# A two-layer graph network with experts: routing by sets of tiles inside the node update, edge tables inside the edge blocks, destinations as bytes

### What is the reference?

```python
x = x + relu(segment_sum(w[:, None] * (_layernorm(x) @ weight)[src], dst))       # layer 0, edges
x = x + moe_top1(_layernorm(x), gate_w, gate_b, w1, b1, w2, b2)                  # 8 experts, capacity
h = _layernorm(x)
m = relu(concat(h[src], h[dst], edge_attr) @ eW1 + eb1) @ eW2 + eb2              # layer 1, edges
x = x + _layer_norm(h + mlp(concat(h, segment_sum(m, dst))), ln_gamma, ln_beta)
x = x + moe_top2(_layer_norm(x), Wr, br, W1, b1, W2, b2)                         # 8 experts, gelu
```

### Which lines change?

The block of the table is gone: its parts for VectorE, ScalarE and TensorE are called at the head of the edge block, with semaphores between the engines where the barrier stood, and its scratch moves from `SCR` to `XTRA`. `node_update0`, `route0` and `experts0` become one block, `update0`. Its tile pipeline is unrolled, reads the sums without a copy by GpSimd, and normalizes on ScalarE instead of VectorE. Routing is done for the sets of tiles 0 to 9, 10 to 19 and 20 to 24 within the pipeline. Semaphores of the phase are cleared at the end of GpSimd's work in `project` and after the second edge stage; the block that adjusted the keys ahead of the second table moves to the head of `project`. The destinations of the second edge stage are read as their low bytes and compared with the low bytes of the nodes. At the very end `combine` waits once a group for both of its loads.

```diff
-            with nc.Block() as block:
-                build_table(block, weights=True)
             with nc.Block() as block:
                 edge_sum0(block, chunk)
...
             @block.gpsimd
             def _(pool):
-
+                pool.wait_ge(t_src, 1)
                 for n in range(TPG * CHUNK):
...
             @block.vector
             def _(dve):
+                table_vector(dve, weights=True)
...
             @block.tensor
             def _(pe):
+                table_tensor(pe, weights=True)
+                pe.wait_ge(t_w, 1)
+                pe.wait_ge(t_read, 1)
...
+        SETS = [range(0, 10), range(10, 20), range(20, NT)]
...
+                for g, tiles in enumerate(SETS):
+                    pool.wait_ge(c_pos, g + 1)
+                    for t in tiles:
+                        nc.gpsimd.indirect_dma_start(
+                            out=BUF0, out_offset=bass.IndirectOffsetOnAxis(ap=to1[:, t:t + 1].bitcast(u32), axis=0),
+                            in_=HN[:, t, :], in_offset=None).then_inc(r_done, 16)
+                experts0_gpsimd(pool)
...
+                every_tile(pe, (turn_sums, 6), (product, 5), (turn_norm, 1), (logits, 0), (rank, 0))
+                experts0_tensor(pe)
...
+                def rank(n, slot, use):
+                    for g, tiles in enumerate(SETS):
+                        if n == (min(tiles[-1] + 4, NT - 1)):
+                            w = len(tiles) * E
+                            pe.wait_ge(c_mem, g + 1)
+                            if g:
+                                pe.wait_ge(c_pos, g)
+                            nc.tensor.matmul(BANKS[7][:, 0:w], upto[:], OH1[:, tiles[0]:tiles[-1] + 1, :].rearrange("p t e -> p (t e)"), start=True, stop=False)
...
+                def members(n, slot, use):
+                    for g, tiles in enumerate(SETS):
+                        if n == tiles[-1]:
...
+                            for t in range(1, k + 1):
+                                st(nc.vector.tensor_tensor(before0[t], before0[t - 1], OH1[:, a + t - 1, :], ALU.add))
+                                st.wait()
+                            dve.sem_inc(c_mem, 1)
+
+                def positions(n, slot, use):
+                    for g, tiles in enumerate(SETS):
+                        if n == min(tiles[-1] + 5, NT - 1):
...
+                every_tile(dve, (update, 5), (invert, 3), (shift, 3), (gather_stats, 5), (aggregate, 4), (read_logits, 0), (members, 0), (positions, 0))
...
+                for s in earlier:
+                    pool.sem_clear(s)
...
-        f_dst = XTRA[0:WIN, 0:UN * GE].bitcast(i32).rearrange("p (k n) -> p k n", n=GE)
+        f_dst = XTRA[0:WIN, 0:UN * GE // 4].bitcast(u8).rearrange("p (k n) -> p k n", n=GE)
...
-                    sp.dma_start(f_dst[:, slot, :], io["dst_row"][ds(group * GE, GE)].partition_broadcast(WIN)).then_inc(f_in[slot], 16)
+                    sp.dma_start(f_dst[:, slot, :], io["dst_low"][ds(group * GE, GE)].partition_broadcast(WIN)).then_inc(f_in[slot], 16)
...
             with nc.Block() as block:
-                build_table(block, weights=False)
-            with nc.Block() as block:
                 edge_sum1(block, chunk)
             with nc.Block() as block:
-                clear(block, table_sems + f_sems)
+                clear(block, table_sems + f_sems + projected)
```

More of the change, by code:

```diff
@@ L327, in build @@
         end_phase()
[L330 to L337, removed]
+        t_in, t_rows, t_base, t_wide, t_sum, t_st, t_src, t_w, t_places, t_read = (
+            sem("t_" + n) for n in ("in_group", "rows", "base", "base_wide", "sums", "st", "sources", "weights", "places", "read"))
+        table_sems = [t_in, t_rows, t_base, t_wide, t_sum, t_st, t_src, t_w, t_places, t_read]
+        scratch = lambda k, width=CHUNK: XTRA[:, 512 + k * CHUNK:512 + k * CHUNK + width]
+        rel, outside = scratch(0, TPG * CHUNK), scratch(TPG, TPG * CHUNK)
+        in_group, past_end = scratch(8)[0:GROUPS, :], scratch(9)[0:GROUPS, :]
+        base_f, above_i = scratch(10)[0:1, :], scratch(11)[0:1, :].bitcast(i32)
+        base_wide, in_block = scratch(12), scratch(13)
+        in_block_i = scratch(9).bitcast(i32)
         by_item = lambda row: row.rearrange("p (j t) -> p j t", t=TPG)
@@ L343, in load_chunks @@
                                   skip_runtime_bounds_check_because="counted up to MAXCHUNKS")
[L345 to L350, removed]
-            size = P if weights else WIN
[L354 to L357, removed]
-                st.wait()
[L359 to L363, removed]
+        part_i, part_f = XTRA[:, 2046:2047].bitcast(i32), XTRA[:, 2047:2048]
@@ new lines, in build, with table_vector @@
+        node_low = scratch(TPG)[0:WIN, :].bitcast(i32)
+        def table_vector(dve, weights):
+            size = P if weights else WIN
+            st = Steps(dve, t_st)
+            st(nc.vector.tensor_scalar(past_end, iota[0:GROUPS, 0:CHUNK], ends[:, 0:1], None, ALU.is_ge))
+            st.wait()
+            nc.vector.scalar_tensor_tensor(in_group, iota[0:GROUPS, 0:CHUNK], starts[:, 0:1], past_end,
+                                           ALU.is_ge, ALU.subtract).then_inc(t_in, 1)
+            dve.wait_ge(t_rows, 1)
+            st(nc.vector.scalar_tensor_tensor(base_f, iota[0:1, 0:CHUNK], float(WIN), BANKS[1][0:1, 0:CHUNK], ALU.mult, ALU.add))
+            st(nc.vector.tensor_copy(group_of[:], BANKS[0][0:1, 0:CHUNK]))
+            st.wait()
+            st(nc.vector.tensor_scalar(base_f, base_f, float(NODES), None, ALU.min))
+            st.wait()
+            dve.sem_inc(t_base, 1)
+            st(nc.vector.tensor_copy(base_of[:], base_f))
+            st(nc.vector.tensor_scalar(above_i, base_f, float(WIN), None, ALU.add))
+            st.wait()
+            dve.sem_inc(t_places, 1)
+            st(nc.vector.tensor_scalar(blk_of[:, 0::2], above_i, size.bit_length() - 1, None, ALU.arith_shift_right))
+            st(nc.vector.tensor_scalar(blk_of[:, 1::2], base_of[:], size.bit_length() - 1, None, ALU.arith_shift_right))
+            dve.wait_ge(t_wide, 1)
+            st(nc.vector.tensor_copy(base_wide, BANKS[5][:, 0:CHUNK]))
+            st(nc.vector.tensor_scalar(node_items[:], BANKS[5][0:WIN, 0:CHUNK], part[0:WIN, 0:1], None, ALU.add))
+            st.wait()
+            if not weights:
+                st(nc.vector.tensor_copy(node_low, node_items[:]))
+                st.wait()
+                st(nc.vector.tensor_scalar(node_low, node_low, 255, None, ALU.bitwise_and))
@@ L370, in _ @@
+                st(nc.vector.tensor_scalar(part_i, part_i, WIN - 1, None, ALU.bitwise_and))
                 st.wait()
[L371 to L374, removed]
@@ L400, in _ @@
[L400 to L424, removed]
@@ new lines, in table_vector @@
+            st.wait()
+            st(nc.vector.scalar_tensor_tensor(outside, rel, -float(WIN - 1), rel, ALU.add, ALU.mult))
+            st.wait()
+            st(nc.vector.tensor_scalar(outside, outside, 0.0, 1024.0, ALU.is_gt, ALU.mult))
+            st.wait()
+            st(nc.vector.tensor_tensor(by_item(key_items[:]), by_tile(6), by_item(outside), ALU.add))
+            for t, by in ((ends, -CHUNK), (starts, -CHUNK), (base, WIN * CHUNK)):
+                st(nc.vector.tensor_scalar(t[:], t[:], float(by), None, ALU.add))
@@ new lines, in table_vector, with table_scalar, table_tensor, pick @@
+            st.wait()
+            dve.sem_inc(t_read, 1)
+        def table_scalar(act, weights):
+            act.wait_ge(t_sum, 1)
+            nc.scalar.activation(by_item(src_items[:]), by_tile(2), ACT.Copy).then_inc(t_src, 1)
+            if weights:
+                act.wait_ge(t_sum, 3)
+                nc.scalar.activation(by_item(w_items[:]), by_tile(4), ACT.Copy).then_inc(t_w, 1)
+                act.wait_ge(t_w, 1)
+        def table_tensor(pe, weights):
+            def pick(bank, rows):
+                for t in range(TPG):
+                    m = nc.tensor.matmul(BANKS[bank][:, t * CHUNK:(t + 1) * CHUNK], rows[:, t * P:(t + 1) * P], in_group, start=True, stop=True)
+                return m
+            pe.wait_ge(t_in, 1)
+            nc.tensor.matmul(BANKS[1][0:1, 0:CHUNK], base[:, 0:1], in_group, start=True, stop=True)
+            nc.tensor.matmul(BANKS[0][0:1, 0:CHUNK], group_id[:, 0:1], in_group, start=True, stop=True).then_inc(t_rows, 1)
+            pick(2, e_src).then_inc(t_sum, 1)
+            pe.wait_ge(t_base, 1)
+            nc.tensor.matmul(BANKS[5][:, 0:CHUNK], ones_row[:], base_f, start=True, stop=True).then_inc(t_wide, 1)
+            pick(3, e_dst)
+            pick(6, e_mod).then_inc(t_sum, 1)
+            if weights:
+                pick(4, e_wt).then_inc(t_sum, 1)
@@ L451, in build @@
         rows_in1 = sems("rows1_in", R1 // 2)
-        b_scaled, b_S, b_pe, b_acc = (sem(n) for n in ("b_scaled", "b_onehot", "b_summed", "b_acc"))
+        b_scaled, b_S, b_pe, b_acc = (phase_sem(n) for n in ("b_scaled", "b_onehot", "b_summed", "b_acc"))
```

(275 more changed lines are left out.)

351 lines of the change are left out of this document (74 added, 277 removed).

### What does the profiler show before the change?

How to read it: one execution, slowest core, us unless ns; L and a number is a source line. 1 busy time by engine, 2 the same in 40 slices (tenths; PEclk the granted TensorE clock), 3 DMA queues, 4 the chain that set the end, 5 groups by cost and what they waited for, 6 DMA issues and landing times. The chain is left out here.

```text
span 2223.2 us, 28618 instructions
## 1 busy us (share of the span) xinstructions
PE 1917.8 (86%) x5862; PEld 968.7 (44%) x5863; DVE 1088.0 (49%) x2308; ACT 674.4 (30%) x1153; POOL 1097.5 (49%) x1158
## 2 busy tenths in 40 slices
PE   1889999999764999798799999999978998499992
PEld 1333333333452666543333333333335555366672
DVE  6223332232360000196588888888863665434445
ACT  1333333333441222132233333333332212122220
POOL 1777777777523000152576666666631456612221
PEclk9965555555776999899799999999989999699996
DMA  4333333333434666187799999999967663122225
GB/s 133 102 101 102 101 102 101 101 101 102 144 111 162 252 255 243 69 287 278 210 265 262 260 261 263 260 262 266 265 190 194 152 153 84 39 65 65 63 60 187
DMA packets 185755, 371.03 MB, mean 167 GB/s; under 512 B 38603, under 2 KB 89631, under 8 KB 185303
## 3 DMA queue, kind: packets, MB, share of 16 engines
q0 software_dynamic: 63488, 188.31, 29.9%
q1 hardware_dynamic: 121848, 181.35, 27.4%
q10 hardware_dynamic: 351, 0.64, 0.1%
HBM read 267.23 MB, written 76.74 MB: 155 GB/s over the span
## 5 line engine op out<-in xcount | busy, mean ns | idle before, releaser
L520 PE MATMUL banks<-SCR 128*128 128x257 f32 x832 | 490.2, 696 | 51.7 <-ACT SCR L485 37.9
L1119 POOL DMA_INDIRECT SCR<-src_proj,src_items x416 | 396.7, 954 | 216.2 <-DVE SCR L1177 91.9
L474 POOL DMA_INDIRECT SCR<-h_rows,src_items x416 | 409.6, 985 | 172.9 <-ACT SCR L485 76.4
L1200 PE MATMUL banks<-SCR 128*128 128x512 f32 x832 | 387.2, 608 | 15.6 <-DVE SCR L1164 14.0
L520 PEld LDWEIGHTS banks<-SCR 128*128 128x128 f32 x832 | 202.6, 303 | 339.2 <-ACT SCR L485 339.2
L1149 ACT ACTIVATE SCR<-SCR 128x1024 f32<-128x1024 f32 x208 | 219.9, 1057 | 364.9 <-DVE SCR L1177 364.9
L485 ACT ACTIVATE SCR<-SCR,w_items 128x256 f32<-128x256 f32 x416 | 211.6, 509 | 329.0 <-DMA SCR<-h_rows,src_items 326.8
L510 DVE TENSOR_TENSOR BIG<-BIG,banks 64x257 f32 x208 | 87.6, 421 | 363.3 <-PE banks L520 360.1
L1177 DVE TENSOR_TENSOR SCR<-SCR,banks 128x1024 f32<-128x1024 f32 x208 | 253.6, 1219 | 16.1 <-DMA SCR<-src_proj,src_items 6.8
L1200 PEld LDWEIGHTS banks<-SCR 128*128 128x128 f32 x832 | 150.4, 191 | 250.2 <-issue 178.4
L1211 PE MATMUL banks<-SCR,zeros 128*64 128x512 f32 x832 | 201.4, 605 | 0.0
(11 more groups left out here) (281 smaller groups left out, 2053.8 us busy)
## 6 DMA issues: line engine op xcount, KB each, us to landing
expert_in<-zeros SPq DMA_DIRECT2D x61, 512.0 KB, 11.1
BIG<-in_L_ffn_w SPq DMA_DIRECT2D x16, 1024.0 KB, 8.6
SCR<-in_attr_t SPq DMA_DIRECT2D x104, 128.0 KB, 4.2
XTRA<-in_dst_row SPq DMA_DIRECT2D x104, 128.0 KB, 4.7
SCR<-dst_proj SPq DMA_DIRECT2D x104, 128.0 KB, 5.6
BIG<-zeros SPq DMA_DIRECT2D x25, 512.0 KB, 4.1
XTRA<-BIG SPq DMA_DIRECT2D x92, 128.0 KB, 4.8
BIG<-in_L_ffn_W SPq DMA_DIRECT2D x16, 512.0 KB, 6.0
```

The source lines that it names most:

```text
L474: nc.gpsimd.indirect_dma_start(out=rows0[:, n % R0, :], out_offset=None, in_=H0, in_offset=bass.IndirectOffsetOnAxis(ap=src_items[:, n:n + ...
L520: mm = nc.tensor.matmul(BANKS[slot][:, 0:257], S0[:, slot, t * P:(t + 1) * P], msg0[:, (slot * TPG + t) % NMSG, :], start=t == 0, stop=t = ...
L1119: nc.gpsimd.indirect_dma_start(out=f_rows[:, n % R1, :], out_offset=None, in_=PROJ, in_offset=bass.IndirectOffsetOnAxis(ap=src_items[:, n: ...
L1200: mm = nc.tensor.matmul(BANKS[t], f_cat[:, slot, t * P:(t + 1) * P], f_rhs[:, slot, :], start=True, stop=True)
```

### How fast was the old version?

| | before |
|---|---|
| time, median of 3 (lowest to highest) | 2230.24 us (2227.31 to 2234.09) |
| profiled execution: time, span | 2225.28 us, 2223.2 us |
| busy share PE, DVE, ACT, POOL | 86%, 49%, 30%, 49% |
| gathers of layer 0 (L474, POOL), 416 | 409.6 us busy, mean 985 ns |
| gathers of layer 1 (L1119, POOL), 416 | 396.7 us busy, mean 954 ns |
| edge products and sums of layer 1 (L1200, L1211, PE) | 387.2 and 201.4 us busy; 15.6 and 0.0 us idle before them |

### Faster or slower?

New time over old: 0.9868, so faster.

The changed kernel takes 2200.15 us (median of 4; 2198.2 to 2206.58) against 2230.88 us of the kernel before in the same runs: a ratio of 0.9868, 95% interval 0.9842 to 0.9893, 30.7 us less. The profiled execution took 2201.08 us with a span of 2199.0 us.

What follows compares the result with a forecast made beforehand. The prediction saw a chain of stages with their bounds unchanged inside, layer 0's edge sums bound by GpSimd's gathers; joints give 7 + 12 + 14.5 - 1 = 32.5 us, from 2230.2 to 2198 us, range 2186 to 2210.

Steps and rivals of the forecast that it cites:

- First table: Layer 0 edge sums: gathers need only the source indices, so the whole stream starts and ends about 7 us earlier.
- Routing: Tile loop to load of experts' rows: ten scatters move under the loop, load starts near 681, 12 us less.
- 9 us more for the chains on VectorE: Tile loop: member and position chains inside it, at 0.28 to 0.47 us a dependent step, lengthen it 9 us.
- The fifteen scatters of tiles 10 to 24: Routing: set 1 gets positions only at the last step, near 659; fifteen scatters follow, to 678.5.
- Second table: Second edge table: clears and extra block go, loads run beside the table; first comparison near 1059.5, 14.5 us less.
- Bytes: Second edge stage: byte destinations save DMA traffic that ends no wait, so no gain.
- the fear that comparing bytes might be slower: Second edge stage: VectorE's 104 comparisons 0.6 us longer each, 62 us back, near 2260; slower overall given 0.03.
- the hope that less DMA might help: Integer run's rival: bytes free DMA and feed the second edge stage; integers lengthen it 5 us or more; no chance given.
- Semaphore clears moved behind the edges: End of the edges: the moved clears cost 1 us.

### Why the prediction came out near, and which terms were off

The time forecast was 2198 us and 2200.15 was measured. The main cause of the 30.7 us is that both edge tables are now built inside the edge blocks: with the tables alone put back in blocks of their own the kernel took 2220.1 us, 20 us of the gain. At the second table most of the gain needs the byte destinations as well: with integers the kernel took 2210.3 us.

The sum came out nearer than its terms. Added up from the two traces, the named terms give 7.1 + 6.7 - 2.1 + 16.2 - 1.8 = 26.1 us and not 32.5: routing gave 5.3 us less than forecast, a cost of 2.1 us had no term, and the second table's 1.7 us more makes up for little of it. That the medians still differ by 30.7 us was in part luck, for some 4.6 us of it stand at none of these joints.

- **First table, forecast 7 us less: right.** The gathers need the source indices and nothing else of the table. They start at 47.43 instead of 54.51, and GpSimd, which issues one behind another, carries that lead through the stage; 6.3 us of it are left when the node update starts.
- **Routing, forecast 12 us less: mis-sized.** The traces show 6.7 us, and the kernel with the three old blocks put back took 2206.1 us, 5.9 more. The step of the forecast that failed is the length of the tile loop. The forecast took 9 us more for the chains on VectorE that find members and positions, and nothing else; from the first zero fill to the last logits the loop took 63.6 us (590.81 to 654.42) instead of 49.0 (597.09 to 646.04), 14.7 more. With the chains moved behind the loop the tiles passed at 1.70 us each and 24 of them were done in 50.7 us, or 52.4 for all 25 by one more step (an estimate). So some 11 of the 14.7 us come from the chains: 4.3, 4.5 and 1.9 us of VectorE's time, and a clock of 0.75 of full from 624 to 636, behind 6 us in which TensorE was busy for half. No run takes these two apart. The other 3 us are the new loop's own, and what makes them is not shown. The Trainium skill, in "TensorE: Matmul & The Clock Gate", section "Part 1: The HAM clock gate", says that the throttled state is the default and that activity lifts it; the trace agrees, with 1.00 from 603 to 618, where TensorE was busy throughout, and 0.50 (1.2 GHz) from 649 to 655, behind 6 us in which it was busy for 1.5. The fifteen scatters of tiles 10 to 24, 1.26 us each, stand behind the last step, as forecast. But stretching the loop is worth it: with the chains and all 25 scatters behind the loop the kernel took 2211.2 us.
- **A cost that the forecast did not have: 2.1 us at the end of the experts.** From the last store of results to the next block's first DMA it takes 6.6 us in all four traces with the merged block and 4.5 in both with separate blocks. The barrier waits for GpSimd's drain: 2.75 us long with the merged block, 0.70 with separate ones, and the next block starts about 0.3 us behind it. The kernel before has another such drain, of 2.10 us, behind its 25 scatters and ahead of the load of the experts' rows, and there the changed kernel has none. So the cost seems to have moved from routing to the end of the experts; no run tests that.
- **Second table, forecast 14.5 us less: right in kind, 16.2 measured.** The dropped semaphore clears and the dropped block are 6.0 (9.0 to 3.0 us from the last store to the table), the table inside the block 10.2 (21.3 to 11.1 us from its first step to the first comparison). With the tables alone put back the second figure returned to 21.6 and the first stayed at 3.4, so the two are separate. Of the 10.2, some 8 need the byte destinations (below).
- **Bytes, forecast as no gain: right for the traffic, wrong for the change.** The second edge stage is TensorE's: 574 us busy of 576 at full clock. With 32-bit destinations it took 575.4 us from first comparison to last addition, with bytes 575.9, so the fear that comparing bytes might be slower and the hope that less DMA might help fall together; a comparison takes 470 to 486 ns from bytes (medians in four kernels) and 470 and 487 from integers (in two). The Trainium skill, in "Trainium Kernel Development and Optimization", section "Key Constraints", says that the DMAs of all queues run on the same 16 engines; no run here takes the queues apart. The mean share of the 16 was 0.94 with integers and 0.82 with bytes, and the lower share made the stage no shorter. What the forecast missed is room: four slots of bytes leave the rest of `XTRA` to the table's scratch, so that the loads run beside the table. With integers over the scratch the loads waited, the first comparison came 8.1 us later, and the kernel took 2210.3 us.
- **Semaphore clears moved behind the edges, forecast 1 us: 1.8.** From the last addition to the next block's first DMA the lead shrinks from 28.3 to 26.5 us.
- **The rest is not a gain or a loss of the change.** The last stage, alike but for one wait, took 568.7 us in the trace before, 571.1 in the changed kernel, and 571.5, 574.5, 574.7 and 577.5 us in the four edits. One trace of each can't tell 2.3 us there from chance. This scatter may be why the traces give 24.2 us and the medians 30.7: the profiled execution of before was 5.6 us below its median, and its last stage is the shortest of the six. That is not shown.

### What carries over to other kernels?

Look at what the first instruction behind a barrier really needs: here a gather needed only the source indices of a table, and its block let the gather go 7 us later. Giving each product of the table a semaphore in place of the barrier was worth 20 of the 30.7 us. When serial steps move into a pipelined loop, price the bound engine of the pipeline as halted for their full length (10.7 us here), add what its clock may lose behind the halt, and price the new loop without them too (3 us here). A DMA share of 98% was no bound here, as TensorE was busy 574 of 578 us beside it; ask instead whether a smaller tile frees room that lets something start sooner.

### What did the runs show of the hardware that was not expected?

- The 16 DMA engines at a mean share of 0.98 for 578 us cost the stage at most 1.7 us: at 0.82 it took 1.7 us less, and at 0.94 it took 0.5 us less than at 0.82.
- VectorE's comparison of 64x512 elements takes 474, 486, 476 and 470 ns from bytes and 487 and 470 ns from 32-bit integers (medians of 104 in six kernels), so the narrower input bought no time of the engine itself.
- GpSimd's drain at the end of the block of the experts took 2.75 us where the block also held the 25 scatters and the tile loop, and 0.70 us where it did not, in four traces against two.
